# Convolution taps in PSUM, two banks for routing products, a wider attention plan and an earlier gelu table

**Profiler page.** The page is one execution under the profiler, slowest core; times in us unless marked ns, Lnnn a source line. Parts: engine busy times, 40 slices in busy tenths (PEclk is TensorE's granted clock), DMA queues, the critical chain, the costliest instruction groups (busy, mean ns, idle before and its releaser), DMA issues.

```text
span 10377.6 us, 109901 instructions
## 1 busy us (share of the span) xinstructions
PE 6483.5 (62%) x37220; PEld 4661.8 (45%) x37220; DVE 6150.8 (59%) x14211; ACT 2658.6 (26%) x6227; POOL 6840.6 (66%) x7064
## 2 busy tenths in 40 slices
PE   4444344785558745675567744686558745686688
PEld 3333222563346523564336622564336623464366
DVE  5555556656755666566655666666665566556323
ACT  3232211322222212222222212232223212222122
POOL 5777777766777577766777677766777677765000
PEclk6656566896779866797778967797769967797889
DMA  4333325212342125212242124211252124311300
GB/s 140 107 120 113 106 71 179 58 52 66 102 135 57 48 71 173 64 52 67 75 161 57 50 69 158 78 53 51 77 174 58 48 70 138 98 55 46 107 32 5
DMA packets 551227, 893.16 MB, mean 86 GB/s; under 512 B 147056, under 2 KB 275312, under 8 KB 548604
## 3 DMA queue, kind: packets, MB, share of 16 engines
q0 software_dynamic: 225792, 462.87, 15.9%
q1 hardware_dynamic: 324872, 423.25, 12.1%
HBM read 788.29 MB, written 97.26 MB: 85 GB/s over the span
## 4 chain that ended last, share of the span: by engine, by line
POOL 43%; PE 20%; DVE 18%; issue 15%; ACT 3%; DMA 1%; SPq 0%; DVEq 0%; POOLq 0%; ACTq 0%
POOL got L552 43%; PE bank L702 6%; DVE samp L1235 6%; DVE got L1233 4%; PE bank L691 4%; PE bank L886 3%; DVE xt L1446 2%; PE bank L632 2%; PE bank L693 1%; PE bank L562 1%; PE back_bank L616 1%; DMA ring<-in_e_w 0%; DVE st L1258 0%; ACT wide L1077 0%; ACT hT L957 0%
## 5 line engine op out<-in xcount | busy, mean ns | idle before, releaser
L552 POOL DMA_INDIRECT got<-patch_table,idx x7056 | 6835.4, 969 | 2734.9 <-issue 2131.1
L702 PE MATMUL bank<-rows,wide 112*112 112x129 f32 x12544 | 1750.5, 285 | 202.4 <-ACT wide L1077 200.2
L702 PEld LDWEIGHTS bank<-rows,wide 112*112 112x112 f32 x12544 | 1636.5, 185 | 518.0 <-ACT wide L1077 287.4
L1235 DVE TENSOR_REDUCE samp<-got 128x128 f32<-128x4608 f32 x196 | 1550.4, 7910 | 6.8
L1233 DVE TENSOR_TENSOR got<-got,front_bank 128x4608 f32<-128x4608 f32 x196 | 969.7, 4947 | 709.9 <-DMA got<-patch_table,idx 708.6
L691 PE MATMUL bank<-flat 128*112 128x448 f16 x4704 | 1198.1, 364 | 11.9 <-DVE flat L1382 9.6
L1077 ACT ACTIVATE wide<-bank 112x448 f32<-112x448 f32 x1568 | 810.0, 540 | 1259.3 <-PE bank L693 1256.3
L1446 DVE SCALAR_TENSOR_TENSOR xt<-bank,share,xt 112x128 f32<-112x128 f32 x1792 | 627.6, 350 | 700.4 <-PE bank L886 652.6
L886 PE MATMUL bank<-c_r_w,u4T 128*112 128x512 f32 x896 | 578.6, 732 | 482.7 <-DVE xt L1446 321.5
L580 PE MATMUL front_bank<-c_w_om,featT 128*128 128x108 f32 x392 | 113.4, 383 | 943.4 <-issue 600.0
L691 PEld LDWEIGHTS bank<-flat 128*112 128x112 f16 x4704 | 604.9, 135 | 121.4 <-issue 29.1
(11 more groups left out here) (226 smaller groups left out, 9120.3 us busy)
## 6 DMA issues: line engine op xcount, KB each, us to landing
ring<-in_e_w SPq DMA_DIRECT2D x1024, 256.0 KB
got<-patch_table,idx POOLq DMA_INDIRECT x7056
patch_table<-ring SPq DMA_DIRECT2D x224, 256.0 KB, 2.2
rows<-in_xT SPq DMA_DIRECT2D x8, 1822.0 KB, 9.7
features<-sel SPq DMA_DIRECT2D x8, 1568.0 KB, 5.8
featT<-features SPq DMA_DIRECT2D x196, 64.0 KB
xin<-in_x SPq DMA_DIRECT2D x196, 64.0 KB
x_dram<-x SPq DMA_DIRECT2D x196, 64.0 KB
```

The costliest lines, as they stand in the source:

```text
L552: pool.indirect_dma_start(got[:, t % 2, k], None, table, bass.IndirectOffsetOnAxis(ap=idx[:, t % 3, k:k + 1], axis=0))\
L702: mm = nc.tensor.matmul(bank[3 + a // 2][0:TT, (a % 2) * V1:(a % 2 + 1) * V1], E[:, g % 4, a * TT:(a + 1) * TT], val[:, t, :], start=(t == ...
L1235: V.tensor_reduce(samp[:].rearrange("p (g c) -> p g c", g=GROUPS), got[:, s].rearrange("p (g k) (q c) -> p g c (k q)", g=GROUPS, q=4), AX. ...
```

**Timings so far.**

| What | Value |
|---|---|
| Median of 3 runs | 10382.57 us (10376.82 to 10396.78) |
| Profiled execution, own time / span | 10379.42 us / 10377.6 us |
| GpSimd busy | 6840.6 us (66%) |
| TensorE matmul busy | 6483.5 us (62%) |
| VectorE busy | 6150.8 us (59%) |
| ScalarE busy | 2658.6 us (26%) |
| Mean granted TensorE clock | 0.768 |
| Gathers | 7,056; the last starts at 9575.1 us |
| Chain of waits, by engine | GpSimd 43%, TensorE 20%, VectorE 18%, issue 15% |

**Computes.**

```python
# layer 0: deformable convolution
h = depthwise_conv3x3(x) + dw_b                     # 9 taps per channel
h = gelu(batch_norm(h))
offset, mask = h @ w_off + b_off, softmax(h @ w_msk + b_msk)
samp = bilinear_sample(x @ w_in + b_in, offset)     # 4 groups x 9 points per position
x = x + gamma1 * layer_norm(sum(samp * mask) @ w_out + b_out)
x = x + gamma2 * layer_norm(gelu(x @ w_fc1 + b_fc1) @ w_fc2 + b_fc2)
...
# layer 3: attention over the 3136 tokens of an image, then 8 experts, top 2
t = t + softmax(u @ u.T) @ u                        # u = layer_norm(t)
v = layer_norm(t)
t = t + sum over top 2 of p_k * (v @ expert_w[k] + expert_b[k])
```

**Patch.**

- Depthwise convolution of images 1 to 7: instead of 9 taps over the whole image (3,136 elements per partition) with the running sum in the SBUF tile `wide`, 9 taps for each of 7 chunks of 448 elements, with the running sum in PSUM bank 4 or 5; ScalarE copies each finished chunk to `wide`. Image 0 stays as it was. VectorE no longer waits for the features of the image before, but for the copy of the chunk two before.
- Routing products: products alternate between PSUM banks 5 and 2 (bank 5 alone before), so product i waits for the reading of product i-2.
- Attention scores use two PSUM banks instead of three, and are made two steps ahead instead of three.
- The plan of an attention chunk is 71.0 instead of 66.0.
- ScalarE loads the gelu table right behind the copy of `x1T`, and the planned times of the copy, of the first product of the MLP and of gelu move by 0.2 to 2 us.

```diff
@@ -103,8 +103,8 @@
         self.tile = 3.6 if n else 1.9
-        self.tap = 11.0 if n else 3.4
-        self.feat = self.begin + 9.3 * self.tap + (4 if n else 2)
+        self.tap = 1.6 if n else 3.4
+        self.feat = self.begin + (64 * self.tap + 4 if n else 9.3 * self.tap + 2)
 
@@ -129,7 +129,7 @@
         self.attend = self.scatter + 71
-        self.chunk = 66.0
+        self.chunk = 71.0
         self.step = self.chunk / IT
@@ -302,6 +302,7 @@
         conv_done = sem("conv_done")
+        conv_copied = sem("conv_copied")
         feat_made = sem("feat_made")
@@ -450,7 +451,7 @@
                             yield at.load
-                            sp.wait_ge(conv_done, n)
+                            sp.wait_ge(conv_done, 1 + (n - 1) * CHUNKS)
                             sp.wait_ge(staged, 2 * n * POS_TILES)
@@ -610,7 +611,7 @@
                         nc.tensor.transpose(back_bank[:, 2 * P:3 * P], x1[:], cst["ident"][:]).then_inc(x1_turned, 1)
-                        yield now + 20
+                        yield now + 19.4
                         pe.wait_ge(x1T_ready, t + 1)
@@ -685,12 +686,12 @@
                     j, t = divmod(g, IT)
-                    if g >= 3:
-                        E_ready.wait(pe, n, g - 2)
+                    if g >= 2:
+                        E_ready.wait(pe, n, g - 1)
                     for a, b in ((uhi, uhi), (uhi, ulo), (ulo, uhi)):
-                        nc.tensor.matmul(bank[g % 3][0:TT, 0:CT], a[:, t * TT:(t + 1) * TT],
+                        nc.tensor.matmul(bank[g % 2][0:TT, 0:CT], a[:, t * TT:(t + 1) * TT],
                                          b[:, j * CT:(j + 1) * CT], start=(a is b), stop=False)
-                    nc.tensor.matmul(bank[g % 3][0:TT, 0:CT], minus1[:], peak[:, j * CT:(j + 1) * CT],
+                    nc.tensor.matmul(bank[g % 2][0:TT, 0:CT], minus1[:], peak[:, j * CT:(j + 1) * CT],
                                      start=False, stop=True).then_inc(score_ready.sem, 1)
@@ -842,13 +843,13 @@
                         peak_ready.wait(pe, n, CHUNKS)
-                        for g in range(3):
+                        for g in range(2):
                             score(n, g)
...
                             mix(n, g)
-                            if g + 3 < STEPS:
-                                score(n, g + 3)
+                            if g + 2 < STEPS:
+                                score(n, g + 2)
 
@@ -878,12 +879,12 @@
                                 a, k = divmod(i, 2)
-                                yield now + 29 + 3.4 * i
+                                yield now + 29 + 3.4 * max(i - 1, 0)
                                 if i == 0:
                                     rbias_added.wait(pe, n, j + 1)
-                                else:
-                                    expert_read.wait(pe, n, j * 2 * CH + i)
-                                nc.tensor.matmul(bank[5][0:TT, 0:4 * C], u4T[:, a * TT:(a + 1) * TT],
+                                elif i >= 2:
+                                    expert_read.wait(pe, n, j * 2 * CH + i - 1)
+                                nc.tensor.matmul(bank[5 - 3 * (i % 2)][0:TT, 0:4 * C], u4T[:, a * TT:(a + 1) * TT],
                                                  cst["r_w"][:, k * 4 * C:(k + 1) * 4 * C], start=True, stop=True)\
@@ -909,8 +910,15 @@
 
+                    def copy_conv(n, j):
+                        act.wait_ge(conv_done, 2 + (n - 1) * CHUNKS + j)
+                        S.copy(wide[:, j * CT:(j + 1) * CT], bank[4 + j % 2][:, 0:CT]).then_inc(conv_copied, 1)
+
                     def feature(n, i):
-                        act.wait_ge(conv_done, n + 1)
+                        if n == 0:
+                            act.wait_ge(conv_done, 1)
+                        else:
+                            act.wait_ge(conv_copied, n * CHUNKS)
                         act.wait_ge(bn_ready, 1)
@@ -922,6 +930,8 @@
                         steps += [(at.fill(i + 2.3), copy_out, i) for i in range(POS_TILES)]
+                        if n:
+                            steps += [(at.begin + at.tap * (9 * j + 9.5), copy_conv, j) for j in range(CHUNKS)]
                         steps.append((at.feat, feature, 0))
@@ -948,10 +958,11 @@
                         root(2 * t + 1)
-                        yield now + 19.5
+                        yield now + 19.3
                         act.wait_ge(x1_turned, t + 1)
                         S.copy(x1T[:], back_bank[:, 2 * P:3 * P]).then_inc(x1T_ready, 1)
-                        yield now + 21.5
+                        S.preload_act_table_set("gelu_and_others")
+                        yield now + 19.5
                         act.wait_ge(h_ready, t + 1)
@@ -1074,7 +1085,7 @@
                                 mix_step.wait(act, n, g - 3)
-                            S.activation(E[:, g % 4], bank[g % 3][0:TT, 0:CT], ACT.Exp).then_inc(E_ready.sem, 1)
+                            S.activation(E[:, g % 4], bank[g % 2][0:TT, 0:CT], ACT.Exp).then_inc(E_ready.sem, 1)
                             if g % IT == IT - 1:
@@ -1130,22 +1141,40 @@
                     V.tensor_tensor(bn_bias[:], bn_bias[:], cst["bn_b"][:], ALU.add).then_inc(bn_ready, 1)
+
+                    def taps(k, r, rows):
+                        return (irows[:, r + k // 3:r + k // 3 + rows, k % 3:k % 3 + W], cst["dw_w"][:, k:k + 1])
                     for n in range(N):
                         at = Feed(n)
-                        for k in range(9):
-                            yield at.begin + at.tap * k
-                            if k == 0:
-                                dve.wait_ge(image_landed, 16 * (n + 1))
-                                if n:
-                                    dve.wait_ge(feat_made, n)
-                            view = irows[:, k // 3:k // 3 + H, k % 3:k % 3 + W]
-                            tap = cst["dw_w"][:, k:k + 1]
-                            if k:
-                                dve.wait_ge(conv_step, n * 8 + k)
-                                ins = V.scalar_tensor_tensor(conv3, view, tap, conv3, ALU.mult, ALU.add)
-                            else:
-                                ins = V.tensor_scalar(conv3, view, tap, None, ALU.mult)
-                            ins.then_inc(conv_step if k < 8 else conv_done, 1)
+                        if n == 0:
+                            for k in range(9):
+                                yield at.begin + at.tap * k
+                                if k == 0:
+                                    dve.wait_ge(image_landed, 16)
+                                view, tap = taps(k, 0, H)
+                                if k:
+                                    dve.wait_ge(conv_step, k)
+                                    ins = V.scalar_tensor_tensor(conv3, view, tap, conv3, ALU.mult, ALU.add)
+                                else:
+                                    ins = V.tensor_scalar(conv3, view, tap, None, ALU.mult)
+                                ins.then_inc(conv_step if k < 8 else conv_done, 1)
+                        else:
+                            for j in range(CHUNKS):
+                                g = (n - 1) * CHUNKS + j
+                                acc = bank[4 + j % 2][:, 0:CT].rearrange("p (h w) -> p h w", w=W)
+                                for k in range(9):
+                                    yield at.begin + at.tap * (9 * j + k)
+                                    if j == k == 0:
+                                        dve.wait_ge(image_landed, 16 * (n + 1))
+                                    view, tap = taps(k, j * CROWS, CROWS)
+                                    if k:
+                                        dve.wait_ge(conv_step, 8 * g + 8 + k)
+                                        ins = V.scalar_tensor_tensor(acc, view, tap, acc, ALU.mult, ALU.add)
+                                    else:
+                                        if g >= 2:
+                                            dve.wait_ge(conv_copied, g - 1)
+                                        ins = V.tensor_scalar(acc, view, tap, None, ALU.mult)
+                                    ins.then_inc(conv_step if k < 8 else conv_done, 1)
 
@@ -1443,7 +1472,7 @@
                                 for e in range(4):
-                                    ins = V.scalar_tensor_tensor(x, bank[5][0:TT, e * C:(e + 1) * C],
+                                    ins = V.scalar_tensor_tensor(x, bank[5 - 3 * (i % 2)][0:TT, e * C:(e + 1) * C],
                                                                  share[:, a, 4 * k + e:4 * k + e + 1], x,
...
                                     if e < 3:
```

**Forecast.** GpSimd's gathers were taken to bound all but the last 800 us. 10382 - 140 (convolution) - 190 (attention plan) - 100 (routing banks) + 40 (scores) = about 9990 us, range 9870 to 10140 us.

**Outcome.** Change in run time: -2.2%.

The kernel after the change takes 10156.9 us (10143.96 to 10159.63, 4 runs) against 10379.69 us before (10371.47 to 10396.78): a ratio of 0.9781, 95% interval 0.9764 to 0.9798. That is 223 us less. The prediction was 9990 us with a range of 9870 to 10140 us: the direction is right, the gain is 57% of what was forecast, and the time lies 17 us above the range.

A forecast was written before the change was run, and what follows sets the result against it.

The forecast's parts named there:

- the convolution: Images 1 to 7: sums in PSUM stop 63 taps holding gathers, some 2.3 us each, 140 us gained.
- the wider attention plan: Attention chunks of 71 instead of 66 plan units spread over 11.0 instead of 10.2 gathered tiles, saving 190 us in all.
- two banks for routing products: Routing: a product overlaps the sum before it; 100 us taken of 321.5 us of TensorE idle ended by VectorE.
- the narrower lead of the scores: Attention scores: one bank fewer and the narrower lead over ScalarE take 40 us back.
- the earlier table load: ScalarE's earlier load of the gelu table: worth under 20 us, not in the sum.
- What bounds the kernel: GpSimd's 7,056 gathers, 6835.4 us busy and 2734.9 us idle, bound all but the last 800 us.
- The attention's three terms: Attention stage: 190 us from the plan and 100 us from routing banks, less 40 us for scores.
- What it assumed of a tile: Attention plan: a tile adds about 10 us to a TensorE-bound chunk and costs 45 us elsewhere.
- The strongest way to slower: Attention: each of 1,568 steps waits 0.4 us for its exponential, adding 630 us, giving 10580 us; slower had chance 0.05.
- The forecast's ceiling of 600 us for the attention stage: Attention: 66 gathers start per 100 us against 81 elsewhere, 18 us in each 100; 600 us to win at most.

**Why the prediction was right in its direction and 167 us too low.**

The kernel went from 10380 to 10157 us, where 9990 us was forecast with 10140 us as the upper end. The forecast had four terms: 140 us from the convolution, 190 us from the wider attention plan, 100 us from two banks for routing products, and 40 us lost to the narrower lead of the scores. The gelu edit (the earlier table load and the planned times around it) was put at under 20 us of gain. It cost 167 us, and that is the main cause of the miss. Differences below are between ratios to the kernel before, times 10380 us; a single one is uncertain by some 25 us.

**What bounds the kernel: right.** GpSimd's 7,056 gathers do. In every kernel that was run the profiled span is the gathers' busy time, their waits for the sum of an earlier tile, 778 to 842 us behind the start of the last one, and a rest of 2200 to 2208 us that hardly changes.

**The convolution, 140 us: right in mechanism and nearly in size.** With this edit alone the kernel took 10236.8 us, 159 us less than before by the ratio, and the gathers were busy 156 us less. The forecast counted one held gather for each of 63 whole-image taps, at 2.3 us; in the trace before, exactly 63 gathers took over 1.5 us, 2.5 us each above the median of 0.94 us. The reason given for the gain, that the sum moves to PSUM, was the smaller part: with the same short taps but the sum in SBUF the kernel after the change took 10191 us instead of 10157 us. A whole-image tap held one gather for up to 3.3 us; short ones hold it for up to 0.5 us. The Trainium skill, "SBUF — State Buffer", section "Who interferes with whom", says that a VectorE instruction with two SBUF inputs contends with a GpSimd instruction that reads SBUF. The traces agree: beside taps with both inputs in SBUF gathers took 3.27 us (whole image) and 1.40 us (448 elements) against 0.94 us, and the 218 gathers that started while a tap with one input in PSUM ran took 0.94 to 0.95 us. But 7 of the 63 held gathers ran beside the first tap of an image, which has one input in SBUF and writes SBUF.

**The attention's three terms, 250 us: right as a sum, wrong in their shares.** Without the gelu edit the other edits reach 9973 us, a ratio of 0.9620 and so 9986 us at the time before. That this is within 5 us of the forecast is luck: the convolution gave 19 us more than its term, and the three terms of plan, routing and scores, 250 us together, gave 236 us (the step from 0.9847 with the convolution alone to 0.9620), made up of shares that were not those forecast. Each share was measured with the gelu edit and the other edits in place, and they don't add up to 236 us:
- The routing banks were put at 100 us. Putting the routing products back on one bank cost 216 us, and VectorE's wait for them went from 281.7 to 666.9 us. The forecast took only the 321.5 us of TensorE's idle time as what there was to win; VectorE, which makes the sums that GpSimd waits for, had waited 652.6 us for these products.
- The wider plan was put at 190 us. With 66 instead of 71 the kernel after the change was 112 us slower. The waits for sums were 153 us shorter with 71, which has the direction of the forecast's mechanism, and 35 us were given back behind the last gather, where the forecast had no term. What it assumed of a tile, 10 us in one chunk of attention and 45 us elsewhere, was not measured.
- The narrower lead was put at 40 us lost. With routing on one bank in both, two score banks and three differ by 4 us, inside the intervals. The strongest way to slower, a wait of 0.4 us in each of 1,568 steps, did not happen: TensorE's wait for exponentials was 453.8 us in all, and 440.2 us with both bank edits undone, so most of it is not of the lead.

The forecast's ceiling of 600 us for the attention stage was too high: GpSimd's waits for sums, which are what can be won there, were 535.6 us in all.

**The step that failed: "The earlier table load is worth under 20 us".** The term was taken as a small gain, with no row of the trace behind it, and left out of the sum; it is a loss of 167 us. With the gelu edit undone and all else kept, the kernel took 9973.1 us instead of 10156.9 us, a step of 0.0161 in the ratio. GpSimd's waits for sums were 280.3 us without it and 442.8 us with it. Two parts of it cost, and were measured apart. First, the new planned times put gelu's wait for TensorE's product about 2 us earlier in ScalarE's planned order: without the early load these times alone cost 106 us. Second, the early load costs 61 us more. ScalarE executes the merged order, and between the early load and gelu the merge put exponentials of other threads 21 times, so that a table was loaded again before the exponential and again before gelu: 42 loads of 1283 ns, 54 us of ScalarE's time. With the old times and 133 such loads the early load alone cost 134 us. The forecast counted what the edit takes off one tile's chain and never asked what the merge puts in the gap between the two lines.

The Trainium skill, "ScalarE: Activation LUTs", section "What ACT_TABLE_LOAD costs", gives 1283 ns for one load and about 1380 ns more for a drain with each switch. This trace agrees with the first (a mean of 1283 ns in every group of loads) and shows no drain of that size around the loads that were looked at: the load at 5729.91 us starts 0.01 us behind the end of another, and after it the exponential started at 5731.20 us, 0.01 us behind its end.

**What stays open.** That the new times cost 106 us is measured, and that it appears as GpSimd's waits for sums (280.3 to 381.8 us) is seen; through which engine's wait it gets there is not settled, since TensorE's wait for exponentials grew only by 40 us (363.4 to 403.3). TensorE's clock may have a part: with the new times its matmuls, equal in number, were busy 6517.2 us at a mean granted clock of 0.777 of full speed (a mix of its two levels), against 6449.0 us at 0.784 without them, and 6549.6 us at 0.776 with the whole gelu edit. No run separates that from the order of the work. The edits also act on each other: without the two bank edits, plan and gelu edit together cost 143 us, and how the plan does there alone was not run, nor was any of the attention's terms taken singly without the gelu edit. With the plan of 66 only 14 extra loads arose instead of 42, so the plan's 112 us already include 28 loads that it brought.

**What to carry to other kernels.**

Where threads are merged into one order per engine by planned times, a line moved by 0.2 or 2 us can cost more than it saves: look at what the merged order puts between a table load and its function, and count the loads (468 instead of 426 here). For an engine that paces the kernel through buffers, count the idle time of the engine that frees the buffers (VectorE here, 652.6 us for the routing products, of which 216 us could be won), and not only that of the engine with the larger share of busy time. A long VectorE instruction whose inputs and output all lie in SBUF should be cut short, or its sum moved to PSUM, when gathers are issued from GpSimd.

**What the runs showed of the hardware that was not expected.**

- A gather that starts while a VectorE tap with two SBUF inputs runs ends 0.82 us behind the end of that tap, whether the tap is 3.48 us long (56 of 56 gathers before the change) or 0.65 to 0.7 us (149 of 180 in the kernel with short taps in SBUF). In the first 1,100 us of that kernel a gather took 984 ns in the mean, against 947 ns with the sum in PSUM and 1142 ns with whole-image taps.
- One SBUF input is enough where the result goes to SBUF as well. Before the change the first tap of each image (1.83 us) held a gather to 2.0 to 2.5 us. Where the gather had started before the tap, it ended 0.12 us behind the tap's end, as here:

```profile
446.11 2.37 POOL L552 DMA_INDIRECT got<-patch_table,idx  x1 [0.30 <-issue]
446.52 1.83 DVE L1147 TENSOR_SCALAR wide<-rows,c_dw_w 128x3136 f32<-128x3136 f32 x1
```

- A first tap of 448 elements with its result in PSUM held no gather, but took 0.68 us, against 0.45 us with its result in SBUF.
- The median gather took 947 ns in four of these kernels (after the change, short taps in SBUF, routing on one bank, both bank edits undone) and 944 ns in the other six. Over 7,056 gathers that is 21 us. Kernels with either value ran on the same chip; the cause is open.
